# Row maxima handed from ScalarE's DMA queue to SyncE's, stores and stack loads moved later, DRAM fills in eight parts

## The chip, the cores and the metric

One core of a Trainium2 chip runs the whole layer. The metric is device time in microseconds (us), the median of the runs shown. TensorE (PE) does the matrix products, VectorE (DVE) and ScalarE (ACT) the elementwise work, GpSimd (POOL) a share of it and the indirect DMAs, SyncE (SP) only issues DMAs. A DMA that SP or ACT issues goes into that engine's own hardware queue, one that POOL issues into the software queue; all of them are carried out by the same 16 DMA engines. Each engine works through its instructions in order, and engines wait for each other by semaphores.

## The reference, cut to what matters

```python
x = L0_attn_x                                             # (4, 512, 128)
h = _layernorm(x, axis=-1) * (1 + ca) + sa
x = x + ga * _L0_attn_ref(h, W_Q, W_K, W_V, W_O)          # 16 heads of 8, RoPE, causal softmax
h = _layernorm(x, axis=-1) * (1 + cb) + sb
x = x + gb * _L0_ffn_ref(h, Wr, W1, b1, W2, b2)           # 8 experts, top 2, capacity 320 by rank, GELU
return x
```

In the attention, per head: `scores = Q @ K.T / sqrt(8)`, masked causally, `attn = softmax(scores)`, `out = attn @ V`.

## The kernel before, in words

**Groups and slots.** The attention runs over 4 batches of 16 heads, in 16 groups of 4 heads: groups 0 to 3 are batch 0, 4 to 7 batch 1, and so on. Per group there are two passes over the scores. The first (`p1`, five units) multiplies `stack_q` by `stack_k`, and DVE takes row maxima out of PSUM (L1082, L1086). The second (`p2`, five units) computes the transposed scores with the negated row maximum added by two further rows of the contraction, so that ACT can apply exp at once (L922); then `pv` multiplies with V. A list written by hand (`schedule`) sets the order of all engines alike: a group has 80 slots (4 per gap, 20 gaps; in the code a place (g, s) counts gaps by 20 slots), a new group starts every 20 slots, and its second pass starts at slot 38. Each engine takes out of this list what is its own and runs it in that order; between engines only semaphores hold, so an engine with nothing to wait for runs ahead of the list.

**Row maxima.** At slots 19 and 21 of a group DVE writes the negated maxima as two bf16 pieces (L1097, L1100); at slot 26 (`mtr`) PE transposes them (L738), ACT copies them to `neg_t` (L934) and issues two DMAs of 4 KB (L939) that put them into two rows of `stack_q`. The first unit of the second pass waits for both (`mrow_ld`).

**Turn of a batch.** For batches 1 to 3 the projected and rotated Q and K are split into three bf16 pieces: `high` and `mid` on ACT (L896, L900), `rest` and `low` on POOL (L563, L569). SP stores the pieces to DRAM (L374, `store_piece`, six DMAs of 128 KB for Q and six for K) and, when they have landed, loads them again in the layout of the stacks (L379, `load_stack`, four DMAs of 384 KB). This happens during the second to fourth group of the batch before; the first pass of the batch waits for its stacks.

**Fills.** POOL fills two DRAM buffers of the expert stage, `slot_dram` (2.6 MB) and `back_dram` (2 MB), from a constant tile (L582). The first use is the indirect send of batch 0 (L613), which waits for all fills. On SP the first expert weights (L442, L445) come behind the list; DVE needs them at L1210.

Of the kernel before, what the change touches and what calls it, by code (L numbers as in the profile page):

```python
# [15 lines left out]
P = 128  # L16
# [5 lines left out]
NT = S // P  # L22
# [10 lines left out]
NG = H // GH  # L33
# [3 lines left out]
MPIECES = 2  # L37

PRODUCTS = ((0, 1, 2, 0, 1, 0), (0, 0, 0, 1, 1, 2))
KROWS = DK * len(PRODUCTS[0])  # L40
MROWS = KROWS + MPIECES
HALVES = 2
PAIR = GH // HALVES
SLOTS_H = H // HALVES
ROWT = P // HALVES
# [19 lines left out]
PV_SLOTS = (P2_AT + 17, P2_AT + 19, P2_AT + 21, P2_AT + 24)  # L65
OT_AT = P2_AT + 26
OTR_SLOTS = (6, 8, 10, 12)
FILL_PARTS = 4

TAIL_CHAIN = {"otr": 0, "ontr": 2, "oproj": 4, "ln2": 6, "norm2": 9, "h2tr": 12, "logit": 14, "rank": 16.9, "send": 17,  # L70
              "gap": 19}
# [6 lines left out]
def schedule():  # L78

    def turn(b):
        stages = ("rope",), ("high", 0), ("rest",), ("mid", 1), ("low", 2)
        return [it for stage, *pieces in stages for it in
                [(stage, b, side) for side in range(2)] + [("store", b, side, i) for i in pieces for side in range(2)]]

    start = [("ln1", 0), ("ctr",), ("wtr",), ("norm1", 0), ("modt",), ("htr", 0), ("proj", 0, 1), ("proj", 0, 0)]
    start += turn(0) + [("stack", 0, 0), ("stack", 0, 1), ("silu_w",)] + [("bc", b) for b in range(B - 1)]
    beside = {}  # L90

    def put(g, slot, *items):
        beside.setdefault((g + slot // GAPS, slot % GAPS), []).extend(items)

    put(0, 0, ("vset",), ("load",))
    put(0, 6, ("v", 0))
    put(0, 18, ("bc", B - 1))
    put(2, 19, ("b1tr",))
    for i in range(FILL_PARTS):
        put(2 + i, 0, ("fill", i))  # L100
    for b in range(1, B):
        g = NG * (b - 1)
        t = turn(b)
        for n, it in ((1, ("ln1", b)), (5, ("norm1", b)), (9, ("htr", b)), (13, ("proj", b, 0)), (17, ("proj", b, 1)),
                      (76, ("v", b))):
            put(g, n, it)

        for n, pair in zip((17, 23, 24, 25, 29, 30, 32, 33), [t[i:i + 2] for i in range(0, len(t), 2)]):
            put(g, n, *pair)
        put(g, 41, ("stack", b, 0), ("stack", b, 1))  # L110
    for b in range(B - 1):
        g = NG * b + 6
        for q in range(NT):
            put(g, OTR_SLOTS[q], ("otr", b, q))

        at = (24, 27, 32, 40, 64, 67, 72, 74, 75) if b < B - 2 else (15, 18, 23, 29, 43, 48, 53, 55, 56)
        for n, stage in zip(at, ("ontr", "oproj", "ln2", "norm2", "h2tr", "logit", "gap", "rank", "send")):
            put(g, n, (stage, b, 0, NT))
        put(g, at[-1] + 2, ("weight", b))

    items = start
    for t in range(GAPS * (GROUPS - 1) + OT_AT):
        for g in range(GROUPS):
            n = t - GAPS * g
            if n % 4 == 0 and 0 <= n < GAPS:
                items.append(("p1", g, n // 4))
            if (n - P2_AT) % 4 == 0 and 0 <= n - P2_AT < GAPS:
                items.append(("p2", g, (n - P2_AT) // 4))
            if n in NEG_SLOTS[0:2]:
                items.append(("neg", g, NEG_SLOTS.index(n)))  # L130
            if n == NEG_SLOTS[2]:
                items.append(("mtr", g))
            if n in PV_SLOTS:
                items.append(("pv", g, PV_SLOTS.index(n)))
            if n == OT_AT:
                items.append(("ot", g))
        items += beside.pop((t // GAPS, t % GAPS), [])
    assert not beside
    items.append(("ot", GROUPS - 1))

    tail = [(at + TAIL_LAG * q, (stage, B - 1, q) + ((q + 1,) if stage != "otr" else ()))
            for stage, at in TAIL_CHAIN.items() for q in range(NT)]
    return items + [it for _, it in sorted(tail)] + [("weight", B - 1)]
# [38 lines left out]
def block_kernel(nc, x, wq, wk, wv, wo, wr, w1, b1, w2, b2, c, wmod, cos, sin, out):  # L182
    with ExitStack() as ctx:
# [140 lines left out]
        mrow_ld = [sem(f"mrow_ld{i}") for i in range(4)]  # L324
# [39 lines left out]
        def freed(key):  # L364
            return misc_free[MISC_BANK[key]]

        def reads(key):
            return MISC_TURN[key] + 1
# [20 lines left out]
        def _(sp):  # L389
# [9 lines left out]
            for it in SCHEDULE:  # L399
                if it[0] == "store" and it[1] + it[2]:  # L400

                    b, side, i = it[1:]
                    sp.wait_ge((high_done, mid_done, piece_done)[i][side], b + 1)
                    store_piece(sp, b, side, i)
                elif it[0] == "store":
                    continue
                elif it[0] == "stack":

                    b, side = it[1:]
                    sp.wait_ge(piece_st[side], STORES * (b + 1))  # L410
                    if b >= 2:
                        sp.wait_ge(s2_full, UNITS * NG * (b - 1))
                    if b:
                        load_stack(sp, b, side, 0, SLOTS_H, stack_ld[b])
                    else:
                        load_stack(sp, 0, side, 0, PAIR, head_ld)
                    if (b, side) == (0, 0):
                        sp.wait_ge(half_done, 3)
                        sp.dma_start(halves[ROWT:P, :], halves[0:ROWT, :]).then_inc(half_ld, 16)
                    if (b, side) == (0, 1):  # L420
                        for i in range(2):
                            load_stack(sp, 0, i, PAIR, SLOTS_H, stack_ld[0])
                        sp.wait_ge(ones_done, 1)
                        for i in range(2):
                            for a in range(HALVES):
                                row = a * ROWT + KROWS
                                sp.dma_start(stack_k[i][row:row + MPIECES, :, :].rearrange("r h (n s) -> r (h n) s", s=P),
                                             ones_b[0:MPIECES, :].unsqueeze(1).broadcast_to([MPIECES, SLOTS_H * NT, P])
                                             ).then_inc(ones_ld, 16)
                elif it == ("load",):  # L430
                    for b in range(2, B):
                        sp.dma_start(x_sb[:, b * NT:(b + 1) * NT, :],
                                     x[b].rearrange("(n p) d -> p n d", p=P)).then_inc(x_ld[b], 16)
                    sp.dma_start(b1_raw, b1.rearrange("e (f p) -> (e f) p", p=P)).then_inc(bias_ld, 16)
                    sp.dma_start(wr_sb[:, :], wr).then_inc(bias_ld, 16)
# [434 lines left out]
        def _(act):  # L870
# [7 lines left out]
            for it in SCHEDULE:  # L878
# [44 lines left out]
                elif kind == "ot":  # L923
                    g = it[1]
                    act.wait_ge(pv_done, g + 1)
                    if g >= NG:
                        act.wait_ge(misc_full, MISC["otr", g // NG - 1, NT - 1] + 1)
                    nc.scalar.copy(o_t[:, g % NG, :], misc(("pv", g, 0))).then_inc(freed(("pv", g, 0)), 1)  # L928
                elif kind == "mtr":
                    g = it[1]  # L930
                    m = full(it)[0:MPIECES * GH * NT, 0:P]
                    if g >= 2:
                        act.wait_ge(mrow_ld[(g - 2) % 4], 16 * HALVES * ((g - 2) // 4 + 1))
                    nc.scalar.copy(neg_t[g % 2][:, :], m).then_inc(freed(it), 1)  # L934
                    act.wait_ge(freed(it), reads(it))
                    b, s0, n = g // NG, (g % NG) * PAIR, MPIECES * PAIR * NT
                    for a in range(HALVES):
                        row = a * ROWT + KROWS
                        act.dma_start(stack_q[b % 2][row:row + MPIECES, s0:s0 + PAIR, :]  # L939
                                      .rearrange("r h (n s) -> r (h n) s", s=P), neg_t[g % 2][a * n:(a + 1) * n, :]  # L940
                                      ).then_inc(mrow_ld[g % 4], 16)
                elif kind == "ontr":
                    if it[1]:
                        act.wait_ge(misc_full, MISC["logit", it[1] - 1, 0, NT] + 1)
                    cols = slice(it[2] * P, it[3] * P)
                    nc.scalar.copy(on_t[:, cols], full(it)[:, cols]).then_inc(freed(it), 1)
                elif kind == "h2tr":
                    cols = slice(it[2] * P, it[3] * P)
                    nc.scalar.copy(h2_t[:, cols], full(it)[:, cols]).then_inc(freed(it), 1)
                elif kind == "gap":  # L950
                    b, lo, hi = it[1:]
                    act.wait_ge(gap_done, NT * b + hi)
                    nc.scalar.activation(gap_e[:, b, lo:hi], gap[:, b, lo:hi], ACT.Exp).then_inc(gape_done, hi - lo)
# [326 lines left out]
```

## Time and profile before

| | us |
|---|---|
| median of 3 runs (398.83 to 402.81) | 401.01 |
| the profiled execution | 401.24 |
| its span, first to last instruction | 399.5 |
| PE busy | 272.8 (68%) |
| DVE busy | 234.0 (59%) |
| POOL busy | 156.9 (39%) |
| ACT busy | 144.1 (36%) |

The granted TensorE clock is 0.81 of full speed on the mean. The profiled execution lies 0.2 us from the median; 1.7 us of it lie outside the span. No engine is busy all the time, so time is lost in waits, and a wait counts where it holds up PE and nothing else is late at that place. The attention fills about 30 to 263 us, the experts about 296 to 373 us.

### The profile page before, as it was taken

The page shows a single profiled execution, that of the slowest core. Times are in us where ns is not written, and L with a number is a line of the kernel's source. Part 1 is how long each engine was busy: PE and PEld are TensorE (multiplying, and loading weights), DVE is VectorE, ACT ScalarE, POOL GpSimd, SP SyncE. Part 2 cuts the span into 40 slices and gives each one's busy share as a digit, 9 for nine tenths or more (in the row PEclk, how much of TensorE's full clock was granted, in tenths as well). Part 3 has the DMA queues.
Part 4 walks back from the last instruction along what each step waited for, and adds up shares of the span by engine and source line. Part 5 has one row for each costly group of instructions (what it writes and reads, how often), then busy time and mean ns, then how long its engine had stood idle before and what let it go on. Part 6 is the DMA issues. An engine that isn't in the chain of part 4 may idle for free.

```text
span 399.5 us, 6737 instructions
## 1 busy us (share of the span) xinstructions
PE 272.8 (68%) x2526; PEld 168.6 (42%) x2526; DVE 234.0 (59%) x576; ACT 144.1 (36%) x209; POOL 156.9 (39%) x191
## 2 busy tenths in 40 slices
PE   3342747497886895769889798965128999999200
PEld 2111323153323442434444253434118999999200
DVE  4579896167646286578686869327635444540045
ACT  2110124164553452534556355641006433333050
POOL 5351446001730033736040435176700465567622
PEclk9957766686969596958999899885559999999855
DMA  5079039920189000169200210010123333312182
GB/s 171 0 212 162 15 93 266 272 49 2 42 238 160 3 1 2 46 155 192 91 0 3 75 36 3 2 54 2 46 78 120 106 121 119 113 51 72 34 236 80
DMA packets 38336, 35.19 MB, mean 88 GB/s; under 512 B 4251, under 2 KB 34564, under 8 KB 38304
## 3 DMA queue, kind: packets, MB, share of 16 engines
q1 hardware_dynamic: 33280, 24.78, 25.5%
q0 software_dynamic: 3584, 9.07, 7.5%
q10 hardware_dynamic: 1440, 0.92, 0.8%
q8 instruction: 20, 0.33, 0.3%
q14 instruction: 12, 0.10, 0.1%
HBM read 18.06 MB, written 16.92 MB: 88 GB/s over the span
## 4 chain that ended last, share of the span: by engine, by line
PE 45%; DVE 22%; DMA 9%; issue 8%; ACT 7%; POOL 6%; ACTq 2%; SPq 0%; POOLq 0%; DVEq 0%
PE ps L766 9%; PE ps L853 8%; PE ps L659 7%; DMA stack_q<-neg_t 7%; PE ps L839 6%; DVE mx L1086 6%; PE ps L667 3%; PE ps L710 3%; ACT probs L922 2%; ACT probs L964 2%; DVE probs L1243 2%; DVE xhat L1001 1%; POOL rstd L547 1%; ACT o_t L928 1%; PE ps L787 1%
## 5 line engine op out<-in xcount | busy, mean ns | idle before, releaser
L922 ACT ACTIVATE probs<-ps 128x1024 f32<-128x1024 f32 x80 | 81.4, 1028 | 86.3 <-PE ps L667 73.7
L1086 DVE TENSOR_REDUCE mx<-ps 128x2 f32<-128x768 f32 (+1 forms) x96 | 79.4, 863 | 24.7 <-PE ps L667 24.4
L621 POOL DMA_INDIRECT back_dram<-probs,dst x40 | 42.1, 1052 | 45.3 <-DVE probs L1221 35.6
L667 PE MATMUL ps<-halves 64*128 64x128 bf16 (+2 forms) x640 | 54.9, 254 | 0.0
L766 PE MATMUL ps<-probs,v_sb 128*32 128x256 f32 (+3 forms) x512 | 54.4, 507 | 0.8 <-ACT probs L922 0.8
L659 PE MATMUL ps<-stack_q,stack_k 50*128 50x512 bf16 (+3 forms) x256 | 35.6, 341 | 23.3 <-DMA stack_q<-neg_t 12.4
L613 POOL DMA_INDIRECT slot_dram<-h,slot x32 | 32.2, 1005 | 37.4 <-DVE slot L1177 28.8
L667 PEld LDWEIGHTS ps<-halves 64*128 64x128 bf16 x640 | 32.8, 108 | 17.6 <-issue 7.2
L964 ACT ACTIVATE probs<-ps,b_t 128x640 f32<-128x640 f32 x32 | 25.4, 796 | 39.8 <-PE ps L839 38.9
L659 PE MATMUL ps<-stack_k,stack_q 48*128 48x512 bf16 (+3 forms) x256 | 36.1, 347 | 4.3 <-ACT probs L922 3.4
L853 PE MATMUL ps<-rope_s,probs 128*128 128x128 f32 x320 | 37.1, 275 | 0.2 <-ACT probs L964 0.2
L853 PEld LDWEIGHTS ps<-rope_s,probs 128*128 128x128 f32 x320 | 36.6, 192 | 0.4 <-ACT probs L964 0.4
L659 PEld LDWEIGHTS ps<-stack_q,stack_k 50*128 50x128 bf16 x256 | 9.7, 100 | 52.3 <-issue 18.2
L1221 DVE TENSOR_TENSOR probs<-ps,stack_k 128x384 f32<-128x384 f32 (+1 forms) x16 | 7.8, 490 | 35.7 <-PE ps L853 35.7
L1082 DVE TENSOR_REDUCE mx<-ps 128x4 f32<-128x1024 f32 x16 | 19.5, 1220 | 14.1 <-PE ps L667 14.1
L839 PE MATMUL ps<-xs_hi,w_hi 128*128 128x320 f32 x64 | 21.7, 339 | 1.7 <-ACT probs L964 1.3
L659 PEld LDWEIGHTS ps<-stack_k,stack_q 48*128 48x128 bf16 x256 | 10.7, 103 | 27.5 <-issue 14.2
L546 POOL TENSOR_SCALAR vpe<-mv 128x4 f32<-128x4 f32 (+1 forms) x11 | 2.5, 225 | 47.9 <-DVE mv L996 47.9
L839 PE MATMUL ps<-xs_hi,w_lo 128*128 128x320 f32 x64 | 20.1, 314 | 0.0
L588 POOL TENSOR_TENSOR x_sb<-ao,x_sb 128x512 f32<-128x512 f32 x3 | 3.8, 1267 | 41.5 <-DVE ao L1118 41.5
L839 PE MATMUL ps<-xs_lo,w_hi 128*128 128x320 f32 x64 | 20.1, 314 | 0.0
L556 POOL TENSOR_TENSOR rope_s<-rope_s,sin_sb 128x512 f32<-128x512 f32 x7 | 8.9, 1269 | 28.3 <-DVE rope_c L1058 24.1
(158 smaller groups left out, 428.8 us busy)
## 6 DMA issues: line engine op xcount, KB each, us to landing
piece_k<-piece SPq DMA_DIRECT2D x24, 128.0 KB, 2.5
slot_dram<-empty POOLq DMA_DIRECT2D x4, 660.0 KB, 8.5
probs<-slot_dram SPq DMA_DIRECT2D x8, 330.0 KB, 3.6
piece_q<-piece SPq DMA_DIRECT2D x18, 128.0 KB, 2.4
stack_q<-piece_q SPq DMA_DIRECT2D x6, 384.0 KB, 6.9
stack_k<-piece_k SPq DMA_DIRECT2D x6, 384.0 KB, 10.8
back_dram<-empty POOLq DMA_DIRECT2D x4, 512.0 KB, 9.7
rope_c<-in_L_ffn_W SPq DMA_DIRECT2D x8, 256.0 KB, 4.0
```

What stands on the lines that cost most here:

```text
L613: pool.indirect_dma_start(slot_dram[:, :], bass.IndirectOffsetOnAxis(ap=slot[:, b, i, k:k + 1], axis=0), h2[b % 2][:, i, :], None, bounds_ ...
L621: pool.indirect_dma_start(back_dram[:, :], bass.IndirectOffsetOnAxis(ap=dst[:, e, n:n + 1], axis=0), y_sb[e % 2][:, n, :], None, bounds_ch ...
L659: nc.tensor.matmul(to[:, a, col:col + tiles * P], left, right, start=n == 0, stop=False, skip_group_check=True)
L667: last = nc.tensor.matmul(diagonals, select[r, :], mask[r, 0:n, at:at + hi - lo], start=False, stop=select is bottom, skip_group_check=True)
L710: nc.tensor.matmul(to, w_t[:, side, :], h_t[:, :], start=True, stop=True).then_inc(misc_full, 1)
L766: last = nc.tensor.matmul(ps_o[VW * j:VW * (j + 1), kc * P:S], v_sb[b % 2][:, kc, h, :], probs[:, g % 2, u, a, col:col + w], start=(kc == ...
L839: last = nc.tensor.matmul(ps_hid[n % 2][:, a, :], w[e % 2][:, f * P:(f + 1) * P], x[e % 2][:, a * HALF:(a + 1) * HALF], start=(i == 0), st ...
L853: last = nc.tensor.matmul(ps_y[i][:, n - tiles[0], :], hid[e % 2][:, f, n * P:(n + 1) * P], w2_sb[e % 2][:, f, :], start=(f == 0), stop=(f ...
L922: nc.scalar.activation(probs[:, g % 2, u, :, :], pair(it), ACT.Exp, scale=SCALE).then_inc(exp_done, 1)
L964: nc.scalar.activation(hid[e % 2][:, f, :].rearrange("p (a s) -> p a s", a=2), ps_hid[n % 2], ACT.Gelu, bias=b1_t[:, n:n + 1]).then_inc(hi ...
L1082: last = nc.vector.tensor_reduce(mx[g % 2][:, :, :, w // P - 1], to.rearrange("p a (j k) -> p a j k", k=w), AX.X, ALU.max)
L1086: last = nc.vector.tensor_reduce(mx[g % 2][:, :, j, tiles - 1], to[:, :, col:col + tiles * P], AX.X, ALU.max)
```

## The change

1. The DRAM fills come in eight parts instead of four, at the places of a table: (3,14), (4,2), (4,10), (4,18), (7,14), (8,2), (8,10), (8,18), where before they stood at (2,0), (3,0), (4,0), (5,0).
2. The two DMAs of row maxima per group are issued by SP instead of ACT, 32 in all. SP waits until ACT has copied `neg_t`.
3. The three store steps of a batch move from slots 24, 30 and 33 to 36, 42 and 47, the stack load from 41 to 50.

```diff
-FILL_PARTS = 4
+FILL_AT = ((3, 14), (4, 2), (4, 10), (4, 18), (7, 14), (8, 2), (8, 10), (8, 18))
+FILL_PARTS = len(FILL_AT)
...
     for i in range(FILL_PARTS):
-        put(2 + i, 0, ("fill", i))
+        put(*FILL_AT[i], ("fill", i))
...
-        for n, pair in zip((17, 23, 24, 25, 29, 30, 32, 33), [t[i:i + 2] for i in range(0, len(t), 2)]):
+        for n, pair in zip((17, 23, 36, 25, 29, 42, 32, 47), [t[i:i + 2] for i in range(0, len(t), 2)]):
             put(g, n, *pair)
-        put(g, 41, ("stack", b, 0), ("stack", b, 1))
+        put(g, 50, ("stack", b, 0), ("stack", b, 1))
...
+                elif it[0] == "mtr":
+                    g = it[1]
+                    b, s0, n = g // NG, (g % NG) * PAIR, MPIECES * PAIR * NT
+                    sp.wait_ge(freed(it), reads(it))
+                    for a in range(HALVES):
+                        row = a * ROWT + KROWS
+                        sp.dma_start(stack_q[b % 2][row:row + MPIECES, s0:s0 + PAIR, :]
+                                     .rearrange("r h (n s) -> r (h n) s", s=P), neg_t[g % 2][a * n:(a + 1) * n, :]
+                                     ).then_inc(mrow_ld[g % 4], 16)
...
                     nc.scalar.copy(neg_t[g % 2][:, :], m).then_inc(freed(it), 1)
-                    act.wait_ge(freed(it), reads(it))
-                    for a in range(HALVES):
-                        act.dma_start(stack_q[b % 2][row:row + MPIECES, s0:s0 + PAIR, :]
...
```

PE and DVE keep their order. On SP, the turn of batch 2 (`neg_t` are row maxima, `piece` the stores, `stack<-piece` the stack loads) was, straight behind the turn of batch 1:

```order
L379 DMA stack_q<-piece_q 48x8x512 x2
L379 DMA stack_k<-piece_k 48x8x512 x2
L374 DMA piece_q<-piece 16x8x512 x3
L374 DMA piece_k<-piece 16x8x512 x3
L374 DMA piece_q<-piece 16x8x512 x2
L374 DMA piece_k<-piece 16x8x512 x2
L374 DMA piece_q<-piece 16x8x512
L374 DMA piece_k<-piece 16x8x512
L379 DMA stack_q<-piece_q 48x8x512 x2
L379 DMA stack_k<-piece_k 48x8x512 x2
```

and is now (six row maxima are those of groups 2 to 4, the two further down those of group 5):

```order
L380 DMA stack_q<-piece_q 48x8x512 x2
L380 DMA stack_k<-piece_k 48x8x512 x2
L437 DMA stack_q<-neg_t 2x8x128 x6
L375 DMA piece_q<-piece 16x8x512 x3
L375 DMA piece_k<-piece 16x8x512 x3
L375 DMA piece_q<-piece 16x8x512 x2
L375 DMA piece_k<-piece 16x8x512 x2
L437 DMA stack_q<-neg_t 2x8x128 x2
L375 DMA piece_q<-piece 16x8x512
L375 DMA piece_k<-piece 16x8x512
L380 DMA stack_q<-piece_q 48x8x512 x2
L380 DMA stack_k<-piece_k 48x8x512 x2
```

The row maxima of a batch's second group stood beside these on ACT's queue; now they stand on SP's, ahead of the last two stores and of the stack load, and the first ten stores stand behind the maxima of the group before.

On POOL, behind the last piece of batch 1 (L569), three fills of two DMAs stood ahead of the layer norm of batch 2 (L546):

```order
L569 TENSOR_TENSOR piece<-rope_s,piece 128x512 x2
L582 DMA slot_dram<-empty 1280x1x132
L582 DMA back_dram<-empty 1024x1x128
L582 DMA slot_dram<-empty 1280x1x132
L582 DMA back_dram<-empty 1024x1x128
L582 DMA slot_dram<-empty 1280x1x132
L582 DMA back_dram<-empty 1024x1x128
L546 TENSOR_SCALAR vpe<-mv 128x4
```

Now one fill of half the size stands there, and two behind that layer norm:

```order
L579 TENSOR_TENSOR piece<-rope_s,piece 128x512 x2
L592 DMA slot_dram<-empty 640x1x132
L592 DMA back_dram<-empty 512x1x128
L556 TENSOR_SCALAR vpe<-mv 128x4
L557 TENSOR_TENSOR rstd<-vpe,half_neg 128x4
L592 DMA slot_dram<-empty 640x1x132
L592 DMA back_dram<-empty 512x1x128
L592 DMA slot_dram<-empty 640x1x132
L592 DMA back_dram<-empty 512x1x128
```

## Rows read from the trace of the kernel before

**Rows 1.** The page: the chain that ended last, shares of the span by line.
```profile
PE ps L766 9%; PE ps L853 8%; PE ps L659 7%; DMA stack_q<-neg_t 7%; PE ps L839 6%; DVE mx L1086 6%; PE ps L667 3%; PE ps L710 3%; ACT probs L922 2%; ACT probs L964 2%; DVE probs L1243 2%; DVE xhat L1001 1%; POOL rstd L547 1%; ACT o_t L928 1%; PE ps L787 1%
```

**Rows 2.** The chain in order of time: start us, us, what.
```profile
64.32 11.49 DMA stack_q<-neg_t
...
122.08 8.86 DMA stack_q<-neg_t
...
186.88 5.83 DMA stack_q<-neg_t
```

**Rows 3.** Timeline of PE, start us, us, what, [idle before]: second passes, groups 1, 2, 5, 6, 9, 10.
```profile
75.85 0.61 PE L659 MATMUL ps<-stack_q,stack_k 50*128 50x512 bf16 x2 [7.69 <-DMA stack_q<-neg_t]
...
87.51 0.39 PE L659 MATMUL ps<-stack_q,stack_k 50*128 50x512 bf16 x2
...
130.99 0.61 PE L659 MATMUL ps<-stack_q,stack_k 50*128 50x512 bf16 x2 [3.87 <-DMA stack_q<-neg_t]
...
145.57 0.39 PE L659 MATMUL ps<-stack_q,stack_k 50*128 50x512 bf16 x2
...
192.75 0.39 PE L659 MATMUL ps<-stack_q,stack_k 50*128 50x512 bf16 x2 [0.83 <-DMA stack_q<-neg_t]
...
204.11 0.39 PE L659 MATMUL ps<-stack_q,stack_k 50*128 50x512 bf16 x2
```

**Rows 4.** Timeline of SP: stores and stack load of batch 2, first expert weights.
```profile
108.81 5.08 SPq L374 DMA_DIRECT2D piece_k<-piece  x3
113.94 1.25 SPq L374 DMA_DIRECT2D piece_q<-piece  x2
...
118.91 0.82 SPq L379 DMA_DIRECT2D stack_q<-piece_q  x2
119.83 0.93 SPq L379 DMA_DIRECT2D stack_k<-piece_k  x2
...
178.55 0.42 SPq L442 DMA_DIRECT2D rope_c<-in_L_ffn_W  x1
```

**Rows 5.** Tile stack_k, 118 to 121 us: the two loads of batch 2's K stack.
```profile
DMA to landing us min/median/max: 8.8/9.7/10.7
```

**Rows 6.** The page's DMA issues: count, KB each, median us from issue to landing.
```profile
piece_k<-piece SPq DMA_DIRECT2D x24, 128.0 KB, 2.5
```

**Rows 7.** Timeline of ACT: row maxima of groups 0, 1, 4, 5, 9, and what follows.
```profile
55.10 0.26 ACT L934 CAST neg_t<-ps 32x128 bf16<-32x128 f32 x1 [3.95 <-PE ps L738]
...
63.40 0.24 ACT L934 CAST neg_t<-ps 32x128 bf16<-32x128 f32 x1
...
109.47 2.29 ACTq L939 DMA_DIRECT2D stack_q<-neg_t  x2
111.80 1.14 ACT L900 CAST piece<-rope_s 128x512 bf16<-128x512 f32 x2 [2.36 <-issue]
...
121.15 0.24 ACT L934 CAST neg_t<-ps 32x128 bf16<-32x128 f32 x1
121.43 1.28 ACTq L939 DMA_DIRECT2D stack_q<-neg_t  x2
...
185.95 0.24 ACT L934 CAST neg_t<-ps 32x128 bf16<-32x128 f32 x1
```

**Rows 8.** Timeline of POOL: first and last of six fills in a row, later work.
```profile
60.23 1.14 POOL L582 DMA_DIRECT2D slot_dram<-empty  x1
...
64.58 1.36 POOL L582 DMA_DIRECT2D back_dram<-empty  x1
...
108.91 2.42 POOL L563 TENSOR_TENSOR rope_s<-rope_c,piece 128x512 f32<-128x512 f32 x2
```

**Rows 9.** Busy time by stretch; behind the engines: granted clock, DMA share, GB/s.
```profile
131.00:141.00 10.00, 10.00 (x79) 5.69 (x81) 3.85 (x5) 4.27 (x6) 0.66 (x1) 0.50 0.01 2
...
193.00:204.00 11.00, 9.72 (x125) 5.53 (x121) 8.04 (x18) 6.67 (x9) 2.42 (x3) 1.00 0.02 5
```

**Rows 10.** Timeline of DVE: first use of the expert weights.
```profile
287.73 0.43 DVE L1210 TENSOR_SCALAR probs<-rope_c 128x512 uint32<-128x512 uint32 x1
```

More of the change, by code:

```diff
@@ L934, in _ @@
                     nc.scalar.copy(neg_t[g % 2][:, :], m).then_inc(freed(it), 1)
-                    act.wait_ge(freed(it), reads(it))
-                    b, s0, n = g // NG, (g % NG) * PAIR, MPIECES * PAIR * NT
-                    for a in range(HALVES):
-                        row = a * ROWT + KROWS
-                        act.dma_start(stack_q[b % 2][row:row + MPIECES, s0:s0 + PAIR, :]
-                                      .rearrange("r h (n s) -> r (h n) s", s=P), neg_t[g % 2][a * n:(a + 1) * n, :]
-                                      ).then_inc(mrow_ld[g % 4], 16)
                 elif kind == "ontr":
```

## The prediction

> **What bounds the kernel now.** First the chain of waits: by line [rows 1] its largest DMA share is 7%, the transfer of the row maxima into the stack (`stack_q<-neg_t`), 4 KB at a time. In order of time [rows 2] three of these hold nearly all of it: 11.5 us from 64.3, 8.9 us from 122.1 and 5.8 us from 186.9. They are the maxima of groups 1, 5 and 9, each the second group of a batch, in which the next batch's pieces are stored and its stacks loaded. Then the timeline of PE, which tells what these cost: it stands idle before the second pass of group 1 for 7.69 us, of group 5 for 3.87 us, of group 9 for 0.83 us [rows 3]; the other 13 groups show no such row. So PE was ready at 75.85 - 7.69 = 68.2, at 127.1 and at 191.9. Why these transfers are late is read from SP and POOL: at 118.9 to 120.8 SP issues the four stack loads of batch 2 [rows 4], the last lands 10.7 us after its issue at 120.3 [rows 5], so at 131.0, and the maxima, issued at 121.4 to 122.7 on ACT's own queue [rows 7], land as PE starts, at 131.0 [rows 3]. They stood behind the loads. In group 1 six fills, three parts of a quarter of both buffers, are issued in a row between 60.2 and 65.9 as well [rows 8], since POOL has no wait between them. After a wait PE runs at the lower clock (1.2 GHz): 131 to 141 shows 0.50 at 10.00 us busy, 193 to 204, behind a short wait, 1.00 [rows 9].
>
> **Row maxima, group 1 to 2.** ACT's copy ends at 63.64 [rows 7]. SP has by then issued ten stores behind the maxima of group 0, at 0.63 us each where nothing crowds it [rows 4]. Two issues take 1.28 us [rows 7]; how fast 4 KB lands alone no row here shows: from below it is nothing, from above, by the nearest row, a 128 KB store, 2.5 us [rows 6]. I take the upper end, 63.64 + 0.64 + 2.5 = 66.8. One fill part of half the size remains beside it, a sixth of what stood there; a sixth of the lateness (75.85 - 66.8 = 9.1) is 1.5 us, so 68.3, and PE is ready at 68.2: the 7.7 us go. **What is late next** is the stack load of batch 1, now behind these maxima: 1.28 us of issue, 2.5 us for the last stores to land (SP waits for that), and 131.0 - 118.9 = 12.1 us for the loads [rows 4, 5], 15.9 us behind the copy, with the 1.5 us of fill 81.0. The maxima of group 2 stand behind it on SP's queue and its second pass waits for them; PE would be there at 68.3 + (87.51 - 75.85) = 80.0. Group 2's second pass thus begins at about 81.0 instead of 87.5 [rows 3]: **-6.5 us**.
>
> **Group 4 to 6.** ACT issues group 4's two DMAs in 2.29 us, and the next cast stands idle 2.36 us "issue" [rows 7]. That goes to SP. The casts then wait for POOL's second `rest`, done at 111.33 [rows 8], and end at 111.9 instead of 112.9: -1.0 us. Group 5's copy ends at 121.39 - 1.0 = 120.4, its maxima land by 120.4 + 0.64 + 2.5 = 123.5, PE is ready at 127.1 - 1.0 = 126.1: the 3.87 us go. Group 5 to 6 took 145.57 - 130.99 = 14.6 us, with 10 us at half clock; group 9 to 10, which does the same work for the next batch at full clock, took 204.11 - 192.75 = 11.4 us [rows 3, 9]: -3.2 us. The stack load ends at 120.4 + 15.9 = 136.3, group 6 is wanted at 126.1 + 11.4 = 137.5: just hidden. Together **-8.1 us**.
>
> **Group 9 to 10.** The 0.83 us go; the stack load ends at 186.19 + 15.9 = 202.1, wanted at 204.11 - 0.83 = 203.3: hidden. **-0.8 us**.
>
> **The rest of the edits, at nothing.** In the other groups ACT loses two issues of 0.64 us each, some 20 us in all, but the chain goes through few of them, and PE rather than ACT's queue ends most waits of exp; without that cover nothing is lost either, as SP pays the issue. Fills 1 and 2, and 5 and 6, have no POOL work between them and will be issued in pairs behind the layer norm of batch 2 and of batch 3; the next POOL work, rotating that batch, waits for products of PE. Fill 7 stands new ahead of batch 3's `rest`, two issues of about 1.1 us; ACT's issue, which stood there too, leaves as much. The last fill stands 17 slots, nearly a group, ahead of the first send. The first expert weights stood at 178.6 on SP [rows 4] and now come behind the maxima of group 15, about 255; they are wanted at 287.7 [rows 10], so 30 us cover them, and the price without cover is their landing alone, under 12 us by the stacks' row.
>
> **The sum.** -6.5 - 8.1 - 0.8 = -15.4 us. Three margins in it are thin (1.0 us short, 1.2 and 1.2 us to spare), each after an idle PE can cost clock again; for that I take back 2 us, about two thirds of the 3.2 us that half clock cost between groups 5 and 6. 401.24 - 13.4 = 387.8, say 388. The profiled execution lies 0.2 us from the median, so the forecast holds for the median too.
>
> **Weighed against it: who is served first.** The row: on ACT's queue, group 5's maxima took 9.5 us, to the end of stack loads issued before them on SP's queue [rows 4, 5, 7]. The Trainium skill ("DMA: Bandwidth & Descriptors", "Queues, rings and completion order") says that each DMA engine takes turns between the queues it has work for, a packet at a time. By that rule ACT's own queue was the better place, the lateness of groups 1 and 5 was not the stacks' doing, and the sum would be -1.0 us. The row disagrees, and my sum follows the row.
>
> **Rivals.**
> 1. *The wait moves instead of going.* Stack loads that land 3 us later than worked out hold up groups 2, 6 and 10, and each wait brings half clock. For it: the thin margins. Price: 3.0 at group 2, 1.8 and 1.8 at the two others, and about 2 us of clock at the first: 8.6 of the 15.4 us go, 394 to 396. Chance 0.2.
> 2. *SP becomes the bound: slower.* Three stores issued beside a fill took 5.08 us, 1.7 us each instead of 0.63 [rows 4]. If the ten stores between two maxima and the two behind them were all so slow, group 1's maxima would be issued 17 us behind group 0's (copied by 55.36, issued by 56.6 [rows 7]), at 73.6, and the stacks land 1.3 + 3.4 + 2.5 + 12.1 us later, at 92.9, 5.4 us behind the old start of group 2; likewise group 5's at 110.7 + 17 = 127.7, the stacks at 147.0, 1.4 us behind. With about as much at batch 3 and lost clock, 405 to 415. It decides where a store's issue takes 1.25 us (group 2) to 1.6 us (group 6) on the mean. Against it: only issues beside fills were slow, and fills are halved. Chance 0.1.
> 3. *Turns between queues*, the rule above as a mechanism: the place of the maxima was harmless, only ACT's 1.0 us comes back. 400. Chance 0.05.
> 4. *The fills are not calmer.* POOL still issues fill 0 right behind batch 1's pieces, where three stood. If half a part delays as much as a whole (3 us), group 2 begins at 82.5 or later: 390 to 393. Chance 0.1.
>
> **How the numbers follow.** The forecast case, 383 to 392, has 0.55. Faster by over 1% means under 397, about what can be told from no change: the forecast, rival 4, and most of rival 1 give 0.76. Within 1%: rival 3, a part of rival 1 and of 2, 0.14. Slower: rival 2 and what I have not seen, 0.10. The range from 381 (the full -15.4 and some of ACT's issues) to 400 leaves out about 2 in 10.
>
> **What would show it.** PE's idle time behind `stack_q<-neg_t` before groups 1, 5 and 9 is under 1 us each, and what there is stands before groups 2, 6 or 10. The clock is 1.00 between groups 5 and 6. No issue of maxima on ACT; SP's stores behind maxima at about 0.6 us. It is wrong if stack loads end a wait of more than 3 us, if SP's issues are 1.25 us or more on the mean, or if the maxima behind ten stores land later than 5 us after their issue.

## The result, and the profile after

The changed kernel takes 383.32 us (median of 4 runs, 380.92 to 386.57); the kernel before, beside it on the chip, 400.9. The ratio is 0.957, 95% interval 0.948 to 0.966: **faster**. The profiled execution took 384.08 us, span 382.1, granted clock 0.827, so 17.2 us less than the profiled execution before (401.24); 13.4 were forecast. Ratios here and below leave out the few executions that ran over 1.5% above the fastest of their kernel.

The page's chain by line, answering [rows 1]: the transfer of the row maxima has fallen from 7% to 2%.

```profile
PE ps L776 10%; PE ps L863 9%; PE ps L669 8%; PE ps L849 7%; DVE mx L1089 6%; PE ps L677 4%; PE ps L720 4%; DMA stack_q<-neg_t 2%; PE ps L786 2%; ACT o_t L938 2%; ACT probs L967 2%; DVE probs L1246 2%; DVE xhat L1004 1%; POOL rstd L557 1%; ACT probs L932 1%
```

In order of time [rows 2] one piece of three is left, and it lies elsewhere, in group 2:

```profile
73.44 7.81 DMA stack_q<-neg_t
```

PE's timeline after, second passes of groups 1, 2, 5, 6, 9 and 10, as in [rows 3]:

```profile
67.71 0.39 PE L669 MATMUL ps<-stack_q,stack_k 50*128 50x512 bf16 x2
...
81.29 0.61 PE L669 MATMUL ps<-stack_q,stack_k 50*128 50x512 bf16 x2 [4.19 <-DMA stack_q<-neg_t]
...
118.03 0.39 PE L669 MATMUL ps<-stack_q,stack_k 50*128 50x512 bf16 x2
...
129.39 0.39 PE L669 MATMUL ps<-stack_q,stack_k 50*128 50x512 bf16 x2
...
175.12 0.39 PE L669 MATMUL ps<-stack_q,stack_k 50*128 50x512 bf16 x2
...
186.47 0.39 PE L669 MATMUL ps<-stack_q,stack_k 50*128 50x512 bf16 x2
```

The idle times of 7.69, 3.87 and 0.83 us before groups 1, 5 and 9 are gone, groups 6 and 10 wait for nothing, and group 2, which did not wait before, now waits 4.19 us. What it waits for stands on SP's timeline: the stores behind the maxima of group 0, those of group 1, the stack loads, the maxima of group 2.

```profile
58.84 2.48 SPq L375 DMA_DIRECT2D piece_k<-piece  x3
61.36 1.99 SPq L375 DMA_DIRECT2D piece_q<-piece  x2
63.39 1.25 SPq L375 DMA_DIRECT2D piece_k<-piece  x2
64.69 1.36 SPq L437 DMA_DIRECT2D stack_q<-neg_t  x2
...
68.43 1.53 SPq L380 DMA_DIRECT2D stack_q<-piece_q  x2
70.00 0.99 SPq L380 DMA_DIRECT2D stack_k<-piece_k  x2
72.72 1.38 SPq L437 DMA_DIRECT2D stack_q<-neg_t  x2
```

The K stack, as in [rows 5], 65 to 78 us:

```profile
DMA to landing us min/median/max: 9.6/10.2/10.8
```

The second K load is issued about 70.5 and lands 10.8 us later, at 81.3; the maxima of group 2 were issued by 74.1, and PE starts at 81.29. The last 4 KB come with the last of the 1.5 MB. Busy time by stretch, columns as in [rows 9]: the clock is 1.00 from group 5 to group 6, where the first 10 us had 0.50, and 0.51 behind the new wait.

```profile
67.00:81.00 14.00, 9.72 (x122) 4.44 (x122) 8.05 (x12) 6.10 (x8) 0.00 (x0) 0.93 0.89 133
81.00:86.00 5.00, 4.71 (x48) 1.93 (x48) 2.58 (x11) 1.93 (x2) 0.02 (x1) 0.51 0.01 3
...
118.00:129.00 11.00, 9.72 (x129) 5.67 (x125) 8.69 (x19) 6.39 (x9) 2.16 (x3) 1.00 0.96 124
```

### The profile page after: what moved, and what is told of

Same layout as the page of the kernel before. It is cut to its first block, busy times and chain, and to the rows that moved or that the text cites. A ratio compares the mean times of both kernels' runs of the same rounds, so it can differ in the third digit from the quotient of the medians.

```text
span 382.1 us, 6745 instructions
## 1 busy us (share of the span) xinstructions
PE 267.5 (70%) x2526; PEld 165.0 (43%) x2526; DVE 233.8 (61%) x576; ACT 144.2 (38%) x209; POOL 162.4 (43%) x199
## 4 chain that ended last, share of the span: by engine, by line
PE 50%; DVE 22%; issue 9%; ACT 7%; POOL 6%; DMA 4%; ACTq 0%; SPq 0%; POOLq 0%; DVEq 0%
PE ps L776 10%; PE ps L863 9%; PE ps L669 8%; PE ps L849 7%; DVE mx L1089 6%; PE ps L677 4%; PE ps L720 4%; DMA stack_q<-neg_t 2%; PE ps L786 2%; ACT o_t L938 2%; ACT probs L967 2%; DVE probs L1246 2%; DVE xhat L1004 1%; POOL rstd L557 1%; ACT probs L932 1%
## 5 line engine op out<-in xcount | busy, mean ns | idle before, releaser
L677 PE MATMUL ps<-halves 64*128 64x128 bf16 (+2 forms) x640 | 53.2, 247 | 0.0
L776 PE MATMUL ps<-probs,v_sb 128*32 128x256 f32 (+3 forms) x512 | 52.3, 489 | 0.8 <-ACT probs L932 0.8
L669 PE MATMUL ps<-stack_q,stack_k 50*128 50x512 bf16 (+3 forms) x256 | 34.2, 329 | 15.0 <-DVE mx L1089 9.3
L677 PEld LDWEIGHTS ps<-halves 64*128 64x128 bf16 x640 | 31.8, 105 | 16.3 <-issue 4.9
L669 PE MATMUL ps<-stack_k,stack_q 48*128 48x512 bf16 (+3 forms) x256 | 35.2, 338 | 2.0 <-ACT probs L932 1.7
```

What stands on the lines that cost most here:

```text
L669: nc.tensor.matmul(to[:, a, col:col + tiles * P], left, right, start=n == 0, stop=False, skip_group_check=True)
L677: last = nc.tensor.matmul(diagonals, select[r, :], mask[r, 0:n, at:at + hi - lo], start=False, stop=select is bottom, skip_group_check=True)
L776: last = nc.tensor.matmul(ps_o[VW * j:VW * (j + 1), kc * P:S], v_sb[b % 2][:, kc, h, :], probs[:, g % 2, u, a, col:col + w], start=(kc == ...
```

## The experiments

Two theories stood against each other. **Order**: what costs is that row maxima are issued behind stack loads of 1.5 MB; which engine or queue issues them does not matter. **Fills**: what costs is the crowd of six fills in a row at group 1. Smaller suspects were ACT's own issue time and SP's slowed stores. The table has the idle time of PE ahead of the second passes, behind `stack_q<-neg_t`, from PE's timeline of each profiled execution, in us. The last two ratios are from one session.

| kernel | ratio to before | group 1 | 2 | 5 | 9 | 10 |
|---|---|---|---|---|---|---|
| before | 1 | 7.69 | 0 | 3.87 | 0.83 | 0 |
| new fills alone | 0.9735 | 0 | 0.31 | 1.36 | 2.58 | 0 |
| order alone, by a wait | 0.9834 | 6.62 | 0.90 | 0 | 0 | 1.55 |
| both, ACT issues | 0.9555 | 0 | 1.30 | 0 | 0 | 1.23 |
| SP issues, old places and fills | 1.0129 | 15.73 | 0 | 4.17 | 1.47 | 0 |
| SP issues, old places, new fills | 1.0002 | 9.88 | 0 | 4.53 | 1.38 | 0 |
| the change, old fills | 0.9818 | 9.40 | 1.43 | 0 | 0 | 0 |
| the change, ACT issues | 0.9536 | 0 | 0.79 | 0 | 0 | 0 |
| the change, again | 0.9540 | 0 | 4.48 | 0 | 0 | 0 |
| the change, stack loads in halves | 0.9435 | 0 | 0 | 0 | 0 | 0 |

### New fills alone

The kernel before with the table of eight fills, nothing else.

```diff
-FILL_PARTS = 4
+FILL_AT = ((3, 14), (4, 2), (4, 10), (4, 18), (7, 14), (8, 2), (8, 10), (8, 18))
...
-        put(2 + i, 0, ("fill", i))
+        put(*FILL_AT[i], ("fill", i))
```

> The kernel before with the fills alone in eight parts at the new places; ACT still issues the row maxima. Theory A (maxima are late because stack loads are issued ahead of them, fills are the smaller part): group 1 still waits 3 to 7 us for its maxima, group 5 still about 4 us, time 396 to 400. Rival B (the fills beside them are the cause): group 1's wait goes to under 1 us, time 391 to 394.

Measured: 389.98 us, ratio 0.9735 (0.9678 to 0.9793): group 1 does as rival B said, and the time lies 1 us below its range. That is far more than the forecast's reading left for the fills. In its trace (ACT, then SP, then PE: what stands between the maxima of group 1 and the stack load, and the waits of groups 5 and 9):

```profile
63.62 1.27 ACTq L940 DMA_DIRECT2D stack_q<-neg_t  x2
...
64.93 0.86 SPq L380 DMA_DIRECT2D stack_q<-piece_q  x2
...
118.63 0.39 PE L660 MATMUL ps<-stack_q,stack_k 50*128 50x512 bf16 x2 [1.36 <-DMA stack_q<-neg_t]
...
177.74 0.61 PE L660 MATMUL ps<-stack_q,stack_k 50*128 50x512 bf16 x2 [2.58 <-DMA stack_q<-neg_t]
```

In the kernel before, on SP's timeline, the stack load stood 0.25 us ahead of these maxima (issued from 63.67, behind the copy that ended at 63.64 [rows 7]):

```profile
63.42 2.25 SPq L379 DMA_DIRECT2D stack_q<-piece_q  x2
```

So this run changes two things at group 1: fewer fills, and, as the stack load, which waits for the last stores, starts later, the maxima get ahead of it. At groups 5 and 9 the order stays as it was, and so do waits.

### Order alone, by a wait

The kernel before; SP waits ahead of a stack load until the maxima of the batch's second group have landed. ACT still issues them, fills and places are the old ones.

```diff
                         sp.wait_ge(s2_full, UNITS * NG * (b - 1))
+                    if b and side == 0:
+                        sp.wait_ge(mrow_ld[1], 16 * HALVES * b)
```

> The kernel before (ScalarE issues the maxima, fills in four parts at the old places, old slots) with one wait more: SyncE issues the stack load of a batch only when the row maxima of group 1, 5 or 9 have landed. Theory A (order of issue is the cause at groups 5 and 9, order and fills together at group 1): no wait at groups 5 and 9, 2 to 8 us at group 1 or 2 for the three fill parts, 391 to 396. Rival B (the order is nothing without the other edits): 400 to 403.

Measured: 396.9 us, 0.9834 (0.9774 to 0.9894), 0.9 us above the range expected, with the waits as expected but for 1.55 us at group 10. Groups 5 and 9 wait no more. Group 1 does (PE, then SP, whose first stack load starts only behind it, then POOL's first and last of the six fills):

```profile
74.84 0.61 PE L661 MATMUL ps<-stack_q,stack_k 50*128 50x512 bf16 x2 [6.62 <-DMA stack_q<-neg_t]
...
74.88 0.85 SPq L379 DMA_DIRECT2D stack_q<-piece_q  x2
...
60.38 1.15 POOL L584 DMA_DIRECT2D slot_dram<-empty  x1
...
64.72 1.36 POOL L584 DMA_DIRECT2D back_dram<-empty  x1
```

ACT issued the maxima from 63.81. With no stack load under way two DMAs of 4 KB took 11 us: at group 1 the six fills, with SP's last store beside them until 67.7, suffice to hold them.

### Both, with ACT still issuing

The two edits above together, none of the rest of the change.

```diff
+FILL_AT = ((3, 14), (4, 2), (4, 10), (4, 18), (7, 14), (8, 2), (8, 10), (8, 18))
...
+                    if b and side == 0:
+                        sp.wait_ge(mrow_ld[1], 16 * HALVES * b)
```

> The same wait on top of the fills in eight parts; ScalarE issues the maxima, stores stay early. Theory A (order and fills are all of the gain): no wait over 1 us at groups 1, 5 and 9, 381 to 385. Rival B (SyncE's issuing or the later stores have a share of their own): 387 to 390, as the fills alone gave.

Measured: 384.54 us, 0.9555 (0.9497 to 0.9613), as expected: the whole gain of the change (0.9540, 0.9497 to 0.9583, in the same session). Alone, order gives 1.7% and fills 2.7%; together 4.5%. That SP issues the maxima adds nothing to it that can be told from noise. The 1.23 us at group 10 is taken up under group 9 below.

### SP issues, at the old places, with old fills

The change without its table of fills and with the old slots; only the issue of the maxima differs from the kernel before, and with it the place of the first expert weights, behind them on SP.

```diff
-        put(*FILL_AT[i], ("fill", i))
+        put(2 + i, 0, ("fill", i))
...
-        for n, pair in zip((17, 23, 36, 25, 29, 42, 32, 47), [t[i:i + 2] for i in range(0, len(t), 2)]):
+        for n, pair in zip((17, 23, 24, 25, 29, 30, 32, 33), [t[i:i + 2] for i in range(0, len(t), 2)]):
...
-        put(g, 50, ("stack", b, 0), ("stack", b, 1))
+        put(g, 41, ("stack", b, 0), ("stack", b, 1))
```

> The kernel before with the row maxima issued by SyncE alone; stores, stack loads and fills stand where they stood. Theory A: the maxima of groups 1, 5 and 9 now stand behind the stack load on SyncE's own queue, so their waits stay (7, 4 and 1 us) and only ScalarE's issue time comes back: 397 to 404. Rival B (the issuing engine makes the gain): 386 to 392.

Measured: 408.35 us, 1.0129 (1.0075 to 1.0183): 1.3% slower, less than the 2% from which a run is called slower here, but clear of no change. It lies above the 397 to 404 expected. PE at group 1, and SP:

```profile
83.27 0.61 PE L668 MATMUL ps<-stack_q,stack_k 50*128 50x512 bf16 x2 [15.73 <-DMA stack_q<-neg_t]
...
65.11 1.86 SPq L379 DMA_DIRECT2D stack_q<-piece_q  x2
70.78 1.87 SPq L379 DMA_DIRECT2D stack_k<-piece_k  x2
72.69 1.84 SPq L436 DMA_DIRECT2D stack_q<-neg_t  x2
```

The copy had ended at 63.15; the maxima now stand behind two waits of SP for stores, and behind the loads. The wait doubles. SP's queue is no better a place for them behind the loads than ACT's was.

### SP issues, at the old places, with new fills

The change with the old slots for stores and stack loads.

```diff
-        for n, pair in zip((17, 23, 36, 25, 29, 42, 32, 47), [t[i:i + 2] for i in range(0, len(t), 2)]):
+        for n, pair in zip((17, 23, 24, 25, 29, 30, 32, 33), [t[i:i + 2] for i in range(0, len(t), 2)]):
...
-        put(g, 50, ("stack", b, 0), ("stack", b, 1))
+        put(g, 41, ("stack", b, 0), ("stack", b, 1))
```

> The changed kernel with stores and stack loads back at the old slots, so that the stack load of a batch stands ahead of the maxima of groups 1, 5 and 9 on SyncE. Theory A: waits of 4 to 8 us at group 1, 3 to 4 us at group 5 and about 1 us at group 9 come back, half clock behind them: 393 to 399. Rival B (the place on the queue doesn't matter, issuing engine and fills do): 383 to 387.

Measured: 401.55 us, 1.0002 (0.9974 to 1.003), worse than the 393 to 399 expected: the gain of the fills is eaten whole. PE at group 1, and SP:

```profile
76.87 0.61 PE L669 MATMUL ps<-stack_q,stack_k 50*128 50x512 bf16 x2 [9.88 <-DMA stack_q<-neg_t]
...
64.13 0.84 SPq L380 DMA_DIRECT2D stack_q<-piece_q  x2
65.01 0.99 SPq L380 DMA_DIRECT2D stack_k<-piece_k  x2
66.04 1.38 SPq L437 DMA_DIRECT2D stack_q<-neg_t  x2
```

Here one small fill stands beside them, and the maxima, copied by 62.9, stand behind the loads on SP's own queue: 9.88 us. With the run of order alone this makes group 1 a place with two sufficient causes, so that either cure alone can fail there. Slots moved without the maxima on SP would do nothing: SP's list holds nothing between the old and the new places except these maxima, so the program is the same instruction for instruction.

### The change, old fills

The change with the four large fills at their old places.

```diff
-FILL_AT = ((3, 14), (4, 2), (4, 10), (4, 18), (7, 14), (8, 2), (8, 10), (8, 18))
-FILL_PARTS = len(FILL_AT)
+FILL_PARTS = 4
...
-        put(*FILL_AT[i], ("fill", i))
+        put(2 + i, 0, ("fill", i))
```

> The changed kernel with the fills back in four parts at the old places. Theory A: groups 5 and 9 keep their gain; three fill parts stand beside the stores of batch 1, slow their issue and the stack load, so group 1 waits 2 to 8 us and group 2 about 5 us: 388 to 394. Rival B (fills are most of the gain): over 395. Rival C (fills cost nothing): 383 to 385.

Measured: 393.86 us, 0.9818 (0.9772 to 0.9865). Groups 5 and 9 wait for nothing, group 1 does (PE, then SP):

```profile
76.58 0.61 PE L668 MATMUL ps<-stack_q,stack_k 50*128 50x512 bf16 x2 [9.40 <-DMA stack_q<-neg_t]
...
61.34 3.80 SPq L374 DMA_DIRECT2D piece_q<-piece  x2
65.18 3.45 SPq L374 DMA_DIRECT2D piece_k<-piece  x2
68.68 3.15 SPq L436 DMA_DIRECT2D stack_q<-neg_t  x2
```

This is the mechanism of rival 2: beside three fills a store's issue costs 1.9 and 1.7 us, the maxima, copied by 63.1, are issued 5.6 us late, and then they are slow themselves. What kept it out of the change is its first edit.

### The change, ACT issues

SP keeps its wait for the copy in its list, so that stores and stack loads keep their new places behind it; the two DMAs go back to ACT.

```diff
                     sp.wait_ge(freed(it), reads(it))
-                    for a in range(HALVES):
-                        sp.dma_start(stack_q[b % 2][row:row + MPIECES, s0:s0 + PAIR, :]
...
                     nc.scalar.copy(neg_t[g % 2][:, :], m).then_inc(freed(it), 1)
+                    act.wait_ge(freed(it), reads(it))
+                    for a in range(HALVES):
+                        act.dma_start(stack_q[b % 2][row:row + MPIECES, s0:s0 + PAIR, :]
```

> The changed kernel, but ScalarE issues the row maxima on its own queue again, while SyncE still waits at the same place of its list for ScalarE's copy, so that stores and stack loads come in the changed order of time. Theory A (what counts is what was issued before, on whatever queue): group 2 still waits 3 to 5 us, for the stack load; the time is that of the changed kernel or up to 3 us more, for ScalarE's issues: 383 to 387. Rival B (SyncE's queue holds them up; on their own queue they are served in turn): group 2's wait goes to under 1 us, 378 to 381.

Measured: 383.56 us, 0.9536 (0.9465 to 0.9607), span 382.1, the same as the change's. In this order ACT's 32 issues are free, and so is the queue. Timelines of ACT and PE at group 2:

```profile
73.64 1.28 ACTq L942 DMA_DIRECT2D stack_q<-neg_t  x2
...
79.26 0.39 PE L662 MATMUL ps<-stack_q,stack_k 50*128 50x512 bf16 x2 [0.79 <-DMA stack_q<-neg_t]
```

And its K stack, issued from 67.9, by tile:

```profile
DMA to landing us min/median/max: 10.2/10.8/11.3
```

The last load, issued at 68.4, lands at 79.7; the maxima of another queue land 0.4 us ahead of it, as PE starts, at 79.26. The wait is 3.4 us shorter than the change's: SP, spared two issues, starts the loads 1.5 us earlier and they end 1.6 us earlier; the maxima land 0.4 us ahead of their end; and PE is ready 1.4 us later, at 78.5 instead of 77.1. So the wait went under 1 us as rival B said, but mostly not by turns between queues, and the time stayed in the range of theory A.

### Stack loads in halves

The change, and each stack is loaded in two halves of its slots: the second half stands behind the maxima of the next group, on a semaphore of its own, for which the first pass of the batch's third group waits.

```diff
         put(g, 50, ("stack", b, 0), ("stack", b, 1))
+        put(g, 67, ("stack2", b, 0), ("stack2", b, 1))
...
-                        load_stack(sp, b, side, 0, SLOTS_H, stack_ld[b])
+                        load_stack(sp, b, side, 0, SLOTS_H // 2, stack_ld[b])
...
+                elif it[0] == "stack2":
+                    load_stack(sp, it[1], it[2], SLOTS_H // 2, SLOTS_H, stack2_ld[it[1]])
...
+                    elif b and g % NG == 2 and u == 0:
+                        pe.wait_ge(stack2_ld[b], STACK_LD)
```

> The changed kernel with the stack load of batches 1 to 3 in two halves: the heads of the batch's first two groups at slot 50, the others at slot 67, behind the maxima of group 2, 6 and 10, with a semaphore of their own that the first pass of the batch's third group waits for. Theory A: group 2's wait of 4.2 us goes to under 1 us, and with it about 7 us of half clock: 377 to 380. Rival B (something else is late at once): 382 to 385.

Measured: 380.16 us, 0.9462 (0.9397 to 0.9527), at the upper end of theory A. Against the change in five rounds, with these expectations:

> The changed kernel once more, for a comparison on one chip with the split loads: 381 to 386, group 2 waits about 4 us.

> The split stack loads once more, beside the changed kernel: 1 to 1.5% under it, 377 to 381, no wait at group 2. Rival: no difference that lies outside the intervals.

Measured there: the change 384.45 us, 0.9540 (0.9497 to 0.9583); halves 380.37 us, 0.9435 (0.9391 to 0.9479). The 4.1 us between them are the wait at group 2, 4.48 us in that run of the change. With halves, the timelines of SP and of PE at group 2:

```profile
68.45 1.50 SPq L382 DMA_DIRECT2D stack_q<-piece_q  x2
70.00 0.93 SPq L382 DMA_DIRECT2D stack_k<-piece_k  x2
72.45 1.38 SPq L441 DMA_DIRECT2D stack_q<-neg_t  x2
73.88 0.88 SPq L382 DMA_DIRECT2D stack_q<-piece_q  x2
...
76.76 0.39 PE L673 MATMUL ps<-stack_q,stack_k 50*128 50x512 bf16 x2
```

And busy time by stretch, columns as before:

```profile
67.00:81.00 14.00, 13.18 (x179) 6.13 (x171) 10.74 (x23) 9.10 (x12) 0.23 (x1) 1.00 0.65 134
```

The maxima stand between the halves, PE waits for nothing, and the clock holds 1.00. This version is faster than the change and the kernel before.

## Why the prediction was right, and where it was off

The forecast of 388 lay 4.7 us above the median, inside the range. The waits at groups 1, 5 and 9 went and one stands at group 2, as it said; two of its causes and several sizes were off, and one of its own signs of being wrong came true. Stretch by stretch, from the starts of the second passes before [rows 3] and after:

| stretch | forecast | measured |
|---|---|---|
| up to group 2 | -6.5 | -6.2 |
| group 2 to 6 | -8.1 | -10.0 |
| group 6 to 10 | -0.8 | -1.5 |
| behind group 10 | 0 | +0.5 |
| taken back for thin margins | +2 | none |
| sum | -13.4 | -17.2 |

These are one execution of each kernel. Another execution of the change gives -6.1, -11.5, -1.7 and +2.3, so no row is firm to the microsecond.

**Group 1 to 2.** The 7.69 us went, and the loads of batch 1 landed at 81.3, worked out as 81.0; in that sum two errors of under 1 us offset each other, as the loads began 0.5 us sooner than put down and took 12.9 us instead of 12.1. But PE was ready for group 2 at 81.29 - 4.19 = 77.1, not at 80.0. This step failed: it took the 11.66 us between the two starts from the kernel before, where part of them ran at the lower clock behind the wait that was being removed. The same work took 9.4 us after (before, then after):

```profile
75.85:87.50 11.65, 11.45 (x114) 5.50 (x114) 6.61 (x10) 6.09 (x8) 0.00 (x0) 0.69 0.59 134
...
67.71:77.10 9.39, 9.01 (x118) 4.35 (x114) 7.38 (x12) 6.10 (x8) 0.00 (x0) 1.00 0.96 148
```

So the wait at group 2, put at 1.0 us, measured 4.19, and the sign "stack loads end a wait of more than 3 us" came true in a kernel that gained what was forecast: it should have asked when the loads land, not how long PE waits.

**The cause at group 1** was half read. The prediction put the lateness on the stack loads and named the fills beside them. But in the kernel before, the first stack load, issued at 63.4, took 14.9 us, to 78.3, and the maxima landed at 75.85, ahead of every load (tile stack_q, 62 to 72 us):

```profile
DMA to landing us min/median/max: 14.9/15.6/16.4
```

Order alone leaves 6.62 us there, with no load under way; beside one small fill, maxima behind the loads on SP's queue leave 9.88. Each is enough to hold the maxima.

**Groups 5 and 9.** At group 5 the reading [rows 4, 5, 7] stood: maxima and loads land together at 131.0, and order alone ends the wait. At group 9 order alone ends it too, but it was not the loads that the maxima landed with: the last load, issued at 178.0, took 11.0 us, to 189.0, and the maxima landed at 192.75. What still landed then were the first expert weights, four DMAs of 256 KB that SP issued behind the loads from 178.55 to 181.12 [rows 4], and the sends of batch 0 that POOL issued until 188.9 (tile rope_s, two of the four weights):

```profile
L445 SPq DMA_DIRECT2D rope_s<-in_L_ffn_W x2: 434/458/483, 179.0 to 180.6; - x2
DMA to landing us min/median/max: 13.7/13.7/13.7
```

The change moves these weights too, to 236.6, since the maxima of the later groups now stand ahead of them on SP; the prediction counted this at nothing. The two runs that order by a wait keep them right behind the loads, and there group 10 waits 1.55 and 1.23 us. No run moves the weights alone. Without the weights, but with the loads ahead and POOL's sends beside them, group 9 still waits 1.38 us: so it is with SP issuing at the old places and new fills.

**Group 4 to 6.** From group 5 to 6 the 3.2 us of clock came back (14.58 to 11.36 us), and the wait of 3.87 us with them. From group 3 to 4 the sum had -1.0 for ACT's issue; PE's starts came 2.1 us closer (13.07 to 10.93). The way was the forecast's: before, the two DMAs held ACT for 2.29 us ahead of the casts [rows 7], its next exps came late, and PE waited 1.76 us for them ahead of group 4; after, the casts wait 0.57 us for POOL, and PE not at all (PE before, then ACT and PE after):

```profile
113.92 0.61 PE L659 MATMUL ps<-stack_k,stack_q 48*128 48x256 bf16 x4 [1.76 <-ACT probs L922]
...
103.50 0.62 ACT L910 CAST piece<-rope_s 128x512 bf16<-128x512 f32 x1 [0.57 <-POOL rope_s L573]
...
106.30 0.39 PE L669 MATMUL ps<-stack_k,stack_q 48*128 48x256 bf16 x4
```

Up to this product the stretch is 1.1 us shorter, what ACT's issue was put down at; the other 1.0 us is behind it, 113.92 to 116.21 against 106.30 to 107.57, at the lower clock before (0.61 us a row) and at the full clock after (0.39). The sum left out this clock. The same wait is 1.80 us with order alone, 1.16 with new fills alone, 0.45 with both, 0.28 with the change and ACT issuing; ACT's two issues took 2.35, 2.11, 1.68 and 1.30 us there. So in the new order ACT's issue costs little. The 1.0 us of clock is not ACT's alone: two executions of the version with halves, where ACT issues nothing, differ by 0.9 us here (11.87 and 10.94), at the lower and at the full clock.

**Margins.** The 2 us taken back were not lost: group 6 and group 10 wait for nothing. Here the prediction was too careful, by 2 of the 3.8 us that it missed.

**Edits at nothing.** The expert weights, issued from 236.6, were needed at 270.1 and nobody waited; the ten stores behind the maxima of group 0 took 7.6 us to issue, 0.76 us each, not the 1.25 of rival 2, and not quite the 0.6 expected: those beside the one half fill took 0.8 to 1.0 us.

**The rivals.** Rival 1 did not come, as the loads were on time, though the wait it named at group 2 did, since PE came early. Rival 2 needs the old fills, as the run with them shows. Rival 3 falls twice: on ACT's queue the maxima of group 2, issued by 74.9, landed at 79.2, with loads issued at 67 to 69 on SP's landing until 79.7; and putting them ahead of the loads is worth 1.7% by itself. The Trainium skill ("DMA: Bandwidth & Descriptors", "Queues, rings and completion order") has each DMA engine alternate between queues a packet at a time. These traces do not show a small transfer getting past a large one by that. Rival 4 was not seen: one half fill cost SP's issues 1 to 2 us and PE at group 1 nothing.

## What to carry to other kernels

In these traces a few KB that someone waited for came in time only where they were issued ahead of the MB that nobody waited for yet; another engine's queue did not get them past, but a large load cut in two with the small one between did. When a wait is removed, work out the next one with the clock that returns: here PE came 2.9 us sooner than put down, mostly for that. Where two causes hold the same place, take each away alone and both together before saying which it was.

## What the runs showed of the hardware

- Two DMAs of 4 KB on ACT's queue took 11 us (63.81 to 74.84) beside 3.5 MB of fills from POOL's queue, with no load from SP's (order alone).
- The issue of a 128 KB store on SP takes 0.6 us where nothing crowds it, up to 1.2 us beside one small pair of fills, 1.7 us, three stores averaged, beside one large pair [rows 4], and 1.7 to 1.9 us, two averaged, beside three (the change, old fills).
- Left open: with the smaller fill the stack load, which waits for the last stores of batch 1, starts later, not sooner, at 64.93 instead of 63.42. That alone turned the order at group 1 with new fills alone, by 0.25 us before and 1.3 us after. Why was not tried.
